# Rearranged node phases in a three-layer graph network: maxima on ACT, splits on DVE, root steps in two buffers

## What was changed

In layers 1 and 2 the maximum with zero moves from DVE to ACT; in layer 2 the sum with `x` becomes a step of POOL. The remainders of the splits move from POOL to DVE, all of layer 1 and the last two groups of layer 0, and DVE clears the sums `aggT` of layer 2 before it splits. The root steps get two buffers for the transposed rows and two places in PSUM, so that the next group is transposed before the last one's product is read. At the end, moments, deviation and scale go group by group behind the row step; ACT scales groups 0 to 3 and DVE the last three, where DVE and POOL took turns after all groups; the stores follow each group.

```diff
+    POOL_SPLITS = 5
+    ACT_SCALES = 4
...
+        yTs = {"ordered": (yT, dst_hi[:, :].rearrange("p (w f) -> p w f", f=F)), "general": (yT, weight.rearrange("p (w f) -> p w f", f=F))}
...
-            def rest(l, h):
-
-                pool.wait_ge(s["split0"], NG * l + h + 1)
...
+            def last_sum(h):
+
                 n = node[2]
-                pool.wait_ge(n["scale_done"], n["past"]["scale_done"] + 1)
-                for h in range(1, NG, 2):
-                    normalise(nc.gpsimd, h).then_inc(n["out_done1"], 1)
+                yw, xw = windows(root[:, h * GW * F:(h + 1) * GW * F]), x_sb[:, h * GW:(h + 1) * GW, :]
+                pool.wait_ge(n["y_done"], n["past"]["y_done"] + h + 1)
+                nc.gpsimd.tensor_tensor(yw, yw, xw, ALU.add).then_inc(n["sum_done"], 1)
+
+            def last_scale(h):
+
+                n = node[2]
+                c = slice(h * GW, (h + 1) * GW)
+                pool.wait_ge(n["rstd"], n["past"]["rstd"] + h + 1)
+                link(nc.gpsimd.tensor_scalar(rs[:, 3, c], mv[:, c, 1], EPS, None, ALU.add))
+                link(nc.gpsimd.tensor_tensor(rs[:, 3, c], rs[:, 3, c], rs[:, 2, c], ALU.mult))
+                link(nc.gpsimd.tensor_scalar(rs[:, 3, c], rs[:, 3, c], 0.5, -1.5, ALU.mult, ALU.add))
+                link(nc.gpsimd.tensor_tensor(rs[:, 3, c], rs[:, 1, c], rs[:, 3, c], ALU.mult))
+                link(nc.gpsimd.tensor_scalar(rs[:, 2, c], rs[:, 3, c], -1.0, None, ALU.mult))
+                nc.gpsimd.tensor_tensor(rs[:, 3, c], mv[:, c, 0], rs[:, 3, c], ALU.mult).then_inc(n["scale_done"], 1)
+
+            def last_step(h):
+                if h < NG:
+                    last_sum(h)
+                if h >= 3:
+                    last_scale(h - 3)
 
             def ordered():
                 pool.wait_ge(s["zero_stored"], 16 * (NG + 1))
                 edge_steps(pool, 0, lambda i, u: scatter(i, u, i * U + u))
-                for h in range(NG + 1):
-                    if h < NG:
-                        rest(0, h)
+                for h in range(POOL_SPLITS + 1):
+                    if h < POOL_SPLITS:
+                        rest(h)
                     if h:
-                        last_part(0, h - 1)
+                        last_part(h - 1)
...
                 for l, table in ((1, x1_dram), (2, h1_dram)):
-                    if l == 2:
-                        for h in range(NG + 1):
-                            if h < NG:
-                                rest(1, h)
-                            if h:
-                                last_part(1, h - 1)
                     all_stored(pool, node[l - 1])
                     far_steps(pool, lambda i, u: far_gather(l, table, i, u))
-                normalise_odd_groups()
+                for h in range(NG + 3):
+                    last_step(h)
...
+                    if l and h >= 0:
+                        positive_rows(l, h)
+                    if l == 2 and g >= 3:
+                        inverse_deviation(n, g - 3, (g - 3) * GW)
+                    if l == 2 and g >= 5 and g - 5 < ACT_SCALES:
+                        normalise(g - 5)
...
+            def positive_rows(l, h):
+
                 n = node[l]
+                yw = root[:, h * GW * F:(h + 1) * GW * F]
+                act.wait_ge(n["row_done"], n["past"]["row_done"] + h + 1)
+                nc.scalar.activation(yw, yw, ACT.Relu).then_inc(n["y_done"], 1)
+
+            def normalise(h):
+                n = node[2]
+                act.wait_ge(n["scale_done"], n["past"]["scale_done"] + h + 1)
+                for w in range(h * GW, (h + 1) * GW):
+                    y = root[:, w * F:(w + 1) * F]
+                    ins = nc.scalar.activation(y, y, ACT.Identity, bias=rs[:, 3, w:w + 1], scale=rs[:, 2, w:w + 1])
+                ins.then_inc(n["out_done"], 1)
...
+            def transposed(l, h, path):
+                n = node[l]
+                act.wait_ge(n["yt_psum"], n["past"]["yt_psum"] + h + 1)
+                if h >= 2:
+                    act.wait_ge(n["root_psum"], n["past"]["root_psum"] + h - 1)
+                nc.scalar.copy(yTs[path][h % 2].rearrange("p w f -> p (w f)"), wide(1)[:, 0:GW * F]).then_inc(n["yt_sb"], 1)
+
+            def root_rows(l, h):
+                n = node[l]
+                act.wait_ge(n["root_psum"], n["past"]["root_psum"] + h + 1)
+                if l == 1 and h == 0:
+                    all_stored(act, n)
+                nc.scalar.copy(root[:, h * GW * F:(h + 1) * GW * F], wide(3 - 3 * (h % 2))[:, 0:GW * F]).then_inc(n["root_done"], 1)
+
+            def roots(l, path):
+                split = path == "ordered"
                 if l == 1 and split:
-                    for h in range(NG + 1):
-                        if h < NG:
+                    for h in range(NG):
+                        positive_rows(1, h)
+                        if h < NG - 1:
                             first_part(1, h)
-                        if h:
-                            middle_part(1, h - 1)
+                transposed(l, 0, path)
+                if l == 1 and split:
+                    first_part(1, NG - 1)
                 for h in range(NG):
-                    act.wait_ge(n["yt_psum"], n["past"]["yt_psum"] + h + 1)
-                    if h >= 1:
-                        act.wait_ge(n["root_psum"], n["past"]["root_psum"] + h)
-                    nc.scalar.copy(yT.rearrange("p w f -> p (w f)"), wide(1)[:, 0:GW * F]).then_inc(n["yt_sb"], 1)
-                    act.wait_ge(n["root_psum"], n["past"]["root_psum"] + h + 1)
-                    if l == 1 and h == 0:
-                        all_stored(act, n)
-                    nc.scalar.copy(root[:, h * GW * F:(h + 1) * GW * F], wide(3)[:, 0:GW * F]).then_inc(n["root_done"], 1)
+                    if h + 1 < NG:
+                        transposed(l, h + 1, path)
+                    if l == 0 and split and h == 1:
+                        middle_part(0, NG - 2)
+                        first_part(0, NG - 1)
+                    if l == 0 and split and h == 3:
+                        middle_part(0, NG - 1)
+                    if l == 1 and split:
+                        middle_part(1, h)
+                    root_rows(l, h)
...
-                    yw = windows(root[:, h * GW * F:(h + 1) * GW * F])
-                    dve.wait_ge(n["rows_psum"], n["past"]["rows_psum"] + h + 1)
-                    for j in range(GW):
-                        w = h * GW + j
-                        ins = nc.vector.scalar_tensor_tensor(yw[:, j, :], wide(2 * (h % 2))[:, j * F:(j + 1) * F], rcnt[:, 1, w:w + 1],
-                                                             yw[:, j, :], ALU.mult, ALU.add)
-                    ins.then_inc(n["row_done"], 1)
-                    dve.wait_ge(n["row_done"], n["past"]["row_done"] + h + 1)
-                    if l == 1:
-                        nc.vector.tensor_scalar(yw, yw, 0.0, None, ALU.max).then_inc(n["y_done"], 1)
-                    else:
-                        link(nc.vector.scalar_tensor_tensor(yw, yw, 0.0, x_sb[:, h * GW:(h + 1) * GW, :], ALU.max, ALU.add))
-                        moments(yw, h * GW).then_inc(n["var_done"], 1)
+                for h in range(NG + 2):
+                    if h < NG:
+                        yw = windows(root[:, h * GW * F:(h + 1) * GW * F])
+                        dve.wait_ge(n["rows_psum"], n["past"]["rows_psum"] + h + 1)
+                        for j in range(GW):
+                            w = h * GW + j
+                            ins = nc.vector.scalar_tensor_tensor(yw[:, j, :], wide(2 * (h % 2))[:, j * F:(j + 1) * F], rcnt[:, 1, w:w + 1],
+                                                                 yw[:, j, :], ALU.mult, ALU.add)
+                        ins.then_inc(n["row_done"], 1)
+                    if l == 2 and h >= 2:
+                        dve.wait_ge(n["sum_done"], n["past"]["sum_done"] + h - 1)
+                        moments(windows(root[:, (h - 2) * GW * F:(h - 1) * GW * F]), (h - 2) * GW).then_inc(n["var_done"], 1)
                 if l == 2:
-                    dve.wait_ge(n["rstd"], n["past"]["rstd"] + 1)
-                    newton(NW).then_inc(n["scale_done"], 1)
-                    dve.wait_ge(n["scale_done"], n["past"]["scale_done"] + 1)
-                    for h in range(0, NG, 2):
-                        normalise(nc.vector, h).then_inc(n["out_done0"], 1)
+                    dve.wait_ge(n["out_done"], ACT_SCALES)
+                    for h in range(ACT_SCALES, NG):
+                        dve.wait_ge(n["scale_done"], n["past"]["scale_done"] + h + 1)
+                        for w in range(h * GW, (h + 1) * GW):
+                            y = root[:, w * F:(w + 1) * F]
+                            ins = nc.vector.tensor_scalar(y, y, mv[:, w, 0:1], rs[:, 2, w:w + 1], ALU.subtract, ALU.mult)
+                        ins.then_inc(n["out_done"], 1)
...
+            def splits(l, h0):
```

(138 more changed lines are left out.)

1 line of the change is left out of this document (added).

## The program it belongs to

```python
def layer0(x, f, rcut, dst, src):
    h = x @ W_in + b_in
    W = (ssp(f @ Wf1 + bf1) @ Wf2 + bf2) * rcut[:, None]
    agg = segment_sum(h[src] * W, dst, n)
    return ssp(agg @ Wo1 + bo1) @ Wo2 + bo2

def sage(x, src, dst, Wl, bl, Wr):
    mean = segment_sum(x[src], dst, n) / maximum(cnt, 1)[:, None]
    return mean @ Wl.T + bl + x @ Wr.T

x = layernorm(x + layer0(x, edge_attr, edge_weight, dst, src))
h = relu(sage(x, src, dst, Wl1, bl1, Wr1))
h = relu(sage(h, src, dst, Wl2, bl2, Wr2))
x = layernorm(x + h)
```

## Where the time went without the edit

| | before |
|---|---|
| median of the runs | 2410.11 us |
| the profiled execution's own time | 2419.5 us |
| its span in the trace | 2417.7 us |
| TensorE (PE) busy | 1989.3 us, 82% |
| vector engine (DVE) busy | 1495.0 us, 62% |
| ScalarE (ACT) busy | 959.5 us, 40% |
| GpSimd (POOL) busy | 1543.2 us, 64% |
| chain that ended last, by engine | PE 52%, POOL 13%, ACT 12%, issue 11%, DVE 9%, DMA 2% |

### Its profile

One profiled execution on the slowest core, in us unless ns is written; L12 is line 12 of the kernel. 1 busy time (PEld: TensorE's weight loads), 2 busy tenths in 40 slices (PEclk: granted clock), 3 DMA queues, 4 the chain that ended last, 5 costly groups with the idle time before them and its releaser, 6 DMA issues.

```text
span 2417.7 us, 59935 instructions
## 1 busy us (share of the span) xinstructions
PE 1989.3 (82%) x19505; PEld 1744.8 (72%) x19505; DVE 1495.0 (62%) x3414; ACT 959.5 (40%) x1452; POOL 1543.2 (64%) x1470
## 2 busy tenths in 40 slices
PE   4677777777777778888774999689999979999993
PEld 2466666666666666766664999579998868999993
DVE  8688888888888887988863777612222251222227
ACT  1277887887887887555540111210000031000000
POOL 0077777777777777777772001377777667777752
PEclk8799999999999999887867999899999977999996
DMA  8334444444444453322225777436666623666641
GB/s 265 119 119 155 154 158 158 152 156 159 153 154 160 155 161 117 88 82 80 80 68 196 272 264 276 166 113 220 220 217 216 213 86 118 223 215 224 213 156 55
DMA packets 184614, 396.13 MB, mean 164 GB/s; under 512 B 75367, under 2 KB 105669, under 8 KB 178239
## 3 DMA queue, kind: packets, MB, share of 16 engines
q1 hardware_dynamic: 139455, 300.74, 37.6%
q0 software_dynamic: 45056, 94.07, 12.0%
HBM read 257.42 MB, written 137.20 MB: 163 GB/s over the span
## 4 chain that ended last, share of the span: by engine, by line
PE 52%; POOL 13%; ACT 12%; issue 11%; DVE 9%; DMA 2%; ACTq 0%; DVEq 0%; POOLq 0%; SPq 0%
PE ps L1846 21%; POOL m_dram L732 10%; PE ps L1926 7%; PE ps L1830 5%; PE ps L1693 4%; PE ps L1785 3%; ACT middle L879 3%; ACT middle L881 3%; ACT root L901 3%; PE ps L1671 2%; PE ps L1723 2%; POOL ring L768 2%; PE ps L1699 2%; PE ps L1967 1%; PE ps L1766 1%
## 5 line engine op out<-in xcount | busy, mean ns | idle before, releaser
L732 POOL DMA_INDIRECT m_dram<-early,add_idx x416 | 471.8, 1134 | 239.7 <-issue 238.8
L1846 PE MATMUL ps<-middle,early 128*128 128x256 bf16 x4998 | 571.9, 274 | 0.0
L1846 PEld LDWEIGHTS ps<-middle,early 128*128 128x128 bf16 x4998 | 493.2, 101 | 55.5
L732 POOL DMA_INDIRECT m_dram<-middle,add_idx x416 | 446.8, 1074 | 126.8 <-issue 125.3
L1414 DVE TENSOR_TENSOR aggT<-ps,aggT 128x32 f32 x576 | 110.6, 192 | 477.9 <-PE ps L1830 418.7
L768 POOL DMA_INDIRECT ring<-h_dram,idx_stage x288 | 272.3, 946 | 90.1 <-issue 84.9
L768 POOL DMA_INDIRECT ring<-x_dram,idx_stage x288 | 272.2, 945 | 87.6 <-issue 83.7
L1693 PE MATMUL ps<-early,wf 21*128 21x128 f32 x1664 | 257.6, 297 | 77.4 <-issue 28.7
L1693 PEld LDWEIGHTS ps<-early,wf 21*128 21x128 f32 x1664 | 217.6, 200 | 132.0 <-issue 128.3
L1723 PE MATMUL ps<-wf,middle 128*128 128x128 f32 x1664 | 269.0, 313 | 0.0
L1699 PE MATMUL ps<-ring,early 32*128 32x128 f32 x1664 | 260.2, 299 | 0.0
(11 more groups left out here) (237 smaller groups left out, 3695.7 us busy)
## 6 DMA issues: line engine op xcount, KB each, us to landing
middle<-a_dram SPq DMA_DIRECT2D x102, 768.0 KB
a_dram<-root SPq DMA_DIRECT2D x119, 448.0 KB, 2.5
root<-m_dram SPq DMA_DIRECT2D x33, 1254.0 KB, 5.8
middle<-a_dram SPq DMA_DIRECT2D x34, 832.0 KB
aggT<-m_dram SPq DMA_DIRECT2D x16, 1254.0 KB, 6.0
ring<-h_dram SPq DMA_DIRECT2D x832, 16.0 KB
early<-in_edge_weight SPq DMA_DIRECT2D x103, 128.0 KB
m_dram<-aggT SPq DMA_DIRECT2D x7, 1848.0 KB, 19.1
```

Of the source, the lines that this page charges most:

```text
L732: nc.gpsimd.indirect_dma_start(out=m_dram[:, :], out_offset=bass.IndirectOffsetOnAxis(ap=add_idx[:, v, j:j + 1], axis=0), in_=msg[v // 4][ ...
L1846: ins = nc.tensor.matmul(ps[:, 1 - u // 4, 0:SPAN], xs[:, k, w, :], a_ring[:, w, :], start=w == 0 and k == 0, stop=w == NW - 1 and k == 2)
```

## Timing with the edit

Change in run time: -1.1%.

The changed kernel took 2385.94 us (median of 4 runs, 2381.52 to 2388.05) beside 2408.49 us for the kernel before: a ratio of 0.9889, 95% interval 0.9869 to 0.9909. Run once more on another chip it took 2383.51 us beside 2413.84 us, ratio 0.988 (0.9848 to 0.9912). So it is faster by 22 us beside one set of runs of the kernel before and by 30 us beside the other.

What follows compares the result with a forecast made beforehand. The gather queue was taken to pace layers 1 and 2, 288 gathers in 362 us in each. Terms of -2, -13, -5 and -15 sum to -35 us, giving 2375 us, range 2363 to 2388.

Steps and rivals of the forecast that it cites:

- The end: End of layer 2, 64 us from its first row product: shorter vector loop and POOL scaling spread into it, -15 us.
- its two terms: At layer 2's end: vector loop loses maximum-and-add, some 7 us; scaling after it, about 10 us less a few for hand-offs.
- The boundary from layer 0 to layer 1: Between layers 0 and 1: two POOL splits of 1.9 us move away, but gathers also need the last store, -2 us.
- The boundary from layer 1 to layer 2, earlier gathers: Between layers 1 and 2: rows final near 1957, no POOL splits, gathers start near 1962 instead of 1975.3, -13 us.
- The same boundary, TensorE's earlier entry through two buffers: Between layers 1 and 2: two-buffered root steps let TensorE enter layer 2 earlier, -5 of the 8 us.
- The 8 us of late entry: Layer 2 takes 378.5 us against 371 in layer 1, as TensorE enters late after root steps; at most 8 us winnable.

## Looking back

### Why the prediction was right in its range and wrong in its parts

The main cause of the measured outcome is the new end. With the old end put back into the changed kernel it took 2401.77 us in place of 2383.51, 18.3 us more, and the new end alone on the old kernel took 2394.20 us in place of 2410.89, 16.7 us less; the end itself shrank from 64 to 47 us. The next part is the move of the split remainders of layer 0's last two groups off POOL, with ACT's part for them moved in among the root steps: a kernel that has this beside the new end, with all other parts put back, took 2385.83 us, 8.4 us less than with the new end alone. Of these, 6.1 us lie between layer 0's last message product and layer 1's first row product (399.5 to 393.5 us); the rest is within what an untouched stretch differs by from trace to trace. The two halves of this part were not separated. Everything else in the change is worth under 5 us (406.1 to 401.5 us from layer 1's first row product to layer 2's).

- The end, forecast at -15 us: right in its mechanism, measured at -17 to -18, but its two terms were off in opposite ways. The loop over the groups was to lose some 7 us and lost 4.8 us, since the vector engine no longer does the maximum and the sum. What follows the last moments was to lose about 10 us, less a few for hand-offs, and fell by 12.1 us, from 25.4 to 13.3: ACT has scaled three of the seven groups by then and ends a fourth 2.6 us later, and 16.8 us of POOL's scaling are gone.
- The boundary from layer 0 to layer 1, forecast at -2 us: too small, measured at -5 (from the last message product to layer 1's first row product 399.0 us before and 394.2 with the change in the second traces; the first gather came 28.0 us after that message product before, 22.7 to 23.2 with the change). The forecast thought that the store of layer 0's rows would hold the gathers until nearly the same moment. In the kernel before, its last part was issued 21.3 us after the last message product, while POOL's splits ran until 27.9 us. With the change it is issued after 19.1 to 19.6 us, and the first gather starts when it has landed, 3.6 to 3.7 us later.
- The boundary from layer 1 to layer 2, earlier gathers, forecast at -13 us: this step failed twice. Without the maxima on the vector engine the rows were to be final 9 us earlier, near 1957 us, at 2.6 us a group. They were final at 1961.8, and counted from the first row product 2.8 us earlier than before, because TensorE's 98 products take 21.80 us, 3.1 us a group, which the trace before the change already showed; with the maxima back on the vector engine the kernel took 2384.43 us, 0.9 us more, within the spread. The last store, put at 5 us without a row for it, let the first gather start 3.3 us after the rows were final. So the first gather did not come 13 us but 9.0 us earlier, and the gathers then took 364 us from first to last in place of 360 to 362, because the vector engine's splits now run beside them. With the splits back on POOL the first gather came 7.6 us later, the gathers took 360 us, and the kernel took 2385.64 us, 2.1 us more (3.3 us in this stretch).
- The same boundary, TensorE's earlier entry through two buffers, forecast at -5 us: this step failed. With one buffer put back TensorE entered layer 2 10.8 us later, and yet the stretch from layer 1's first row product to layer 2's was 401.8 us, the same as with two: for four gathers POOL takes 5.0 us and TensorE 4.74 us, so TensorE catches up. The 8 us of late entry that the forecast meant to win back stood in the traced execution of the kernel before, where the root steps ran at half clock and TensorE came 12.7 us later than in a second trace of the same kernel, too late to catch up; the second trace has 406.7 us there in place of 415.4. The traced execution was 9 us over the median of the timed runs, which the table of times already showed.

So the sum of -35 us was too large by 5 to 12 us, and the measured 2385.94 us lies in the forecast's 2363 to 2388 only because that range was wide enough for these two steps to fail, while the other two steps brought more than forecast; that is luck and not a right account. Why the clock came back sooner in one execution than in the other was not tested. Nor is it known how often the kernel before runs so: it was 22 us slower than the changed kernel beside one set of runs and 30 us beside another, and part of this difference may be such executions.

The gathers' loss is seen here in the trace of the changed kernel (start us, us, engine, line, op):

```profile
1972.05 1.09 DVE L1604 TENSOR_TENSOR early<-dst_col,early 128x896 bf16<-128x896 f32 x1
1972.20 1.75 POOL L766 DMA_INDIRECT ring<-h_dram,idx_stage  x1 [0.30 <-issue]
...
1974.26 0.94 POOL L766 DMA_INDIRECT ring<-h_dram,idx_stage  x1 [0.30 <-issue]
```

The gather that begins during the vector engine's subtraction takes 1.75 us and ends 0.81 us after it; the next takes 0.94 us, the usual time. In the two traces of the changed kernel nine gathers of layer 2 took 1.23 to 1.76 us; each began during such a subtraction and ended 0.81 or 0.82 us after it. The Trainium skill, on the page "SBUF — State Buffer", section "Who interferes with whom", says that a vector instruction with two SBUF inputs contends with a GpSimd instruction that reads SBUF, and calls the port pair that they share an exclusive lock; the trace agrees, since the gather waited out the 1.09 us subtraction. The same section of the Trainium skill tells of a probe in which a `tensor_tensor` did not stall a DMA; here gathers that POOL issues were held up by one, and for this case the measurement decides. That the ports are the cause was not isolated by a run; that the move of the splits brings the loss was isolated, by putting the splits back (busy time of the gathers 272.4 us with the splits on POOL, 275.0 to 275.4 us with them on the vector engine).

### What to carry to other kernels

Before a gap in a trace is counted as winnable, compare the traced execution with the median of the timed runs: here 9 us more than the median were a stretch that a second trace of the unchanged kernel did not have. In a stage that a queue of gathers paces, price a part by what it does to the first gather and to the gathers' own pace; a faster entry of an engine that catches up anyway brings nothing, as long as the lateness is one that it can make up (10.8 us were made up here, with the root steps at half clock the lateness was not). Look for serial work after the last group of a loop first: taking it into the loop brought 17 of the 22 to 30 us here.

### What the runs showed of the hardware

- After some 12.4 us of idle TensorE, the same root steps of the same program ran at a granted clock of 0.50 (1.2 GHz) in all windows from 1970 to 2010 us in one execution; in another the clock was 0.92 from 1980 to 1990 and 1.00 (2.4 GHz) from 1990 to 2000. A root step took 6.7 us in the first and 4.1 us in the second, and the stretch to layer 2's first row product was 8.7 us longer.
- Work of 0.63 us on the vector engine (a maximum over 128x896 values) took up to 2.24 us while POOL ran subtractions over tiles of the same size, and 0.63 us each time without them.
- Gathers issued by POOL took 0.94 us each, and up to 1.76 us when they began during a two-input operation of the vector engine, ending 0.81 or 0.82 us after it.
